# Spare PSUM banks for group 1 in the opening, splits in two pieces, and another end of a fused transformer layer

### What does this kernel compute?

```python
xn = layernorm(x)                                   # x: 8 x 256 x 128
qkv = xn @ Wqkv + bqkv                              # 16 heads of 8
q, k = rope(q), rope(k)
attn = softmax(q @ k.T / sqrt(8)) @ v @ Wout + bout
r = sigmoid(xn @ gate_w + gate_b)                   # 16 experts, top 2, normalised
moe = sum of the 2 chosen experts: (silu(xn @ wg) * (xn @ wu)) @ wd    # inner 64
shared = (silu(xn @ swg) * (xn @ swu)) @ swd
out = x + attn + (xn + shared + moe)
```

### Which lines change?

Group 1's transposes go into bank Y, its four rotary products into S2b, PV, S2a and Y, and group 0's values into S2a, at places in the opening ahead of the scores. ScalarE and VectorE read them there. The splits of batch 1 leave GpSimd's loop and stand ahead of it; those of the later batches are placed anew and are cut in two pieces around the weighting and rounding. At the end, the last two blocks put their scores for the exponentials into four banks (S2 and S1), all four heads ahead of the rest of the block; VectorE does the copy of PV for batch 6 and the last three hid_hi in ScalarE's place; and the last batch is copied, transposed and divided in two halves.

```diff
...
-    "G2a": {1: -4, 2: 4, 3: 12},
-    "G3a": {1: -2, 2: 6, 3: 15},
+    "G2a": {2: 4, 3: 12},
+    "G3a": {2: 6, 3: 15},
     "T1": {0: 5, 1: 9, 2: 13, 3: 17, 4: 21, 5: 25, 6: 29, 7: 32},
     "O1": {1: 10, 3: 19, 5: 27, 6: 31, 7: 33},
-    "G1": {1: -5, 2: 3, 3: 11},
-    "G4a": {0: -5, 1: -1, 2: 8, 3: 16},
+    "G1": {2: 3, 3: 11},
+    "G4a": {1: -1, 2: 8, 3: 16},
 }
 EARLY_B = {
     "G4b": {1: -4, 2: 4, 3: 12},
-    "G2b": {1: -3, 2: 5, 3: 13},
-    "G3b": {1: -1, 2: 8, 3: 16},
+    "G2b": {2: 5, 3: 13},
+    "G3b": {2: 8, 3: 16},
     "G5": {0: -6, 1: -2, 2: 7, 3: 15},
     "G6": {0: -5, 1: 2, 2: 9, 3: 17},
     "T2": {0: 6, 1: 10, 2: 14, 3: 18, 4: 22, 5: 26, 6: 30, 7: 33},
+    "T1b": {7: 31},
...
-    (0, 0, 1): -6, (0, 1, 1): -5,
-    (1, 0, 0): -2, (1, 0, 1): -1, (1, 1, 0): 0, (1, 1, 1): 2,
+    (1, 0, 0): -5, (1, 0, 1): -3, (1, 1, 0): -4, (1, 1, 1): -1,
...
+NO_MAXIMA = NBLK - LEAD
+FOUR_BANKS = NBLK - 2
+LAST_ROUNDINGS = NO_MAXIMA + CHLEAD - 1
...
+        ROPE_BANK = (S2[1], PV, S2[0], Y)
...
+        def exp_bank(head):
+            banks = S2 + S1 if head >= NQ * FOUR_BANKS else S2
+            return banks[head % len(banks)]
...
-                        for hg in range(2):
+                        for hg in range(2) if g < B - 1 else (1,):
...
+                elif kind == "T1b":
+                    pe.wait_ge(pv_half_copied, 1)
+                    take_b((kind, g))
+                    for t in range(SB):
+                        last = nc.tensor.transpose(FB[:, 2 * t * P:(2 * t + 1) * P], pv_sb[:, 0, t * P:(t + 1) * P], ident_sb[:])
+                    last.then_inc(fb_ready, 1)
...
+                if head < NQ * FOUR_BANKS + 2:
+                    if head >= 2:
+                        pe.wait_ge(exp_done, head - 1)
+                elif head < NQ * FOUR_BANKS + 4:
+                    pe.wait_ge(s1_read, len(S_USE))
+                else:
+                    pe.wait_ge(exp_done, head - 3)
...
+            def spare_transposes():
+                for t in range(NTB):
+                    pe.wait_ge(xn_ready, NTB + t + 1)
+                    last = nc.tensor.transpose(Y[:, t * P:(t + 1) * P], xn[:, 1, t, :], ident_sb[:])
+                last.then_inc(spare_x_ready, 1)
+            def spare_values():
+                pe.wait_ge(ld_wv, 16)
+                pe.wait_ge(fa_read, A_USE["G1", 0] + 1)
+                for t in range(NTB):
+                    last = nc.tensor.matmul(S2[0][:, t * P:(t + 1) * P], xT[:, 0, t * P:(t + 1) * P], wv_sb[:],
+                                            start=True, stop=True)
+                last.then_inc(spare_v_ready, 1)
+            def spare_rope(at):
+                if at == 0:
+                    pe.wait_ge(xlo_ready, 2)
+                if ROPE_BANK[at] is S2[0]:
+                    pe.wait_ge(spare_v_read, 1)
+                if ROPE_BANK[at] is Y:
+                    pe.wait_ge(spare_x_read, 1)
+                split_product(ROPE_BANK[at][:], wqk_hi[:, at, :], wqk_lo[:, at, :],
+                              xT_hi[:, 1], xT_lo[:, 1]).then_inc(spare_rope_ready, 1)
...
+            spare_transposes()
             fill_b("G4b", 0)
             for blk in range(FIRST, LAST + 1):
                 n, q = blk + CHLEAD, blk + LEAD
+                if FOUR_BANKS <= blk < NBLK:
+                    for i in range(NQ):
+                        exp_scores(blk, i)
                 for i in range(NQ):
                     if i == 1 and 0 <= blk - 1 < NBLK:
                         attend(blk - 1)
...
                     if i == 3:
                         for kind, g in late_a(blk):
                             fill_a(kind, g)
-                    if 0 <= blk < NBLK:
+                    if 0 <= blk < FOUR_BANKS:
                         exp_scores(blk, i)
                     if 0 <= q < NBLK:
                         max_scores(q, i)
                     if i == 0 and n < NCHUNKS:
                         up(n, "hg")
+                    if i == 2 and n == 0:
+                        spare_values()
+                    if i == 0 and n == 1:
+                        for at in range(4):
+                            spare_rope(at)
...
+                    act.wait_ge(spare_x_ready, 1)
+                    nc.scalar.activation(xT_hi[:, 1, :], Y[:], ACT.Copy)
+                    nc.scalar.activation(xT[:, 1, :], Y[:], ACT.Copy).then_inc(spare_x_read, 1)
...
+                    if i == 1 and blk == NBLK:
+                        act.wait_ge(pv_done, NBLK)
+                        act.wait_ge(pv_half_copied, 1)
+                        nc.scalar.activation(pv_sb[:, 1, :], PV[:, T:], ACT.Copy).then_inc(pv_copied, 1)
...
-                    if i == 2 and 0 <= n - 1 < NCHUNKS:
+                    if i == 2 and n == 0:
+                        act.wait_ge(spare_v_ready, 1)
+                        act.wait_ge(vx_const, 1)
+                        v = S2[0][:].rearrange("p (t a r d) -> p t a r d", t=NTB, r=2, d=D)
+                        nc.scalar.activation(vx[:, 0, :, 0, :, 0:D], v[:, :, :, 0, :], ACT.Copy)
+                        nc.scalar.activation(vx[:, 0, :, 1, :, 2 * D:3 * D], v[:, :, :, 1, :], ACT.Copy).then_inc(spare_v_read, 1)
+                    if i == 2 and 0 <= n - 1 < LAST_ROUNDINGS:
...
+            def read_spare_rope(w):
+                dve.wait_ge(parts_done[1], PARTS * (1 + w))
+                for half in range(2):
+                    at = 2 * w + half
+                    dve.wait_ge(spare_rope_ready, at + 1)
+                    nc.vector.scalar_tensor_tensor(rope[:, w, half, :], ROPE_BANK[at][:], bias_sb[:, at:at + 1],
+                                                   (cos_sb, sin_sb)[half][:], ALU.add, ALU.mult).then_inc(spare_rope_read, 1)
...
+            def attention_half(bank, hg):
+                both = bank[:].rearrange("p (t u a k) -> p t u a k", t=SB, u=2, k=2 * D)[:, :, hg]
+                rden_half = rden[:].rearrange("p (t u) a -> p t u a", u=2)[:, :, hg]
+                after(nc.vector.reciprocal(rden_half, both[:, :, :, D]))
+                attn_half = attn[:].rearrange("p t (u a d) -> p t u a d", u=2, d=D)[:, :, hg]
+                return nc.vector.tensor_tensor(attn_half, both[:, :, :, 0:D],
+                                               rden_half.unsqueeze(3).broadcast_to([P, SB, 2 * NQ, D]), ALU.mult)
+            def round_hidden(m):
+                dve.wait_ge(gu_weighted, m + 1)
+                dve.wait_ge(down_done, m - 1)
+                nc.vector.tensor_copy(hid_hi[:, m % 2, :], gu[:, m % 2, :]).then_inc(hid_hi_ready, 1)
...
+                    if i == 1 and blk == NO_MAXIMA:
+                        dve.wait_ge(pv_done, blk)
+                        dve.wait_ge(fa_ready, A_USE["T1", B - 3] + 1)
+                        nc.vector.tensor_copy(pv_sb[:].rearrange("p a t -> p (a t)"), PV[:]).then_inc(pv_copied, 1)
+                    if i == 1 and blk == NBLK - 2:
+                        dve.wait_ge(pv_done, blk)
+                        dve.wait_ge(fa_ready, A_USE["T1", B - 2] + 1)
+                        nc.vector.tensor_copy(pv_sb[:, 0, :], PV[:, 0:T]).then_inc(pv_half_copied, 1)
...
+                    if i == 2 and LAST_ROUNDINGS <= n - 1 < NCHUNKS:
+                        round_hidden(n - 1)
...
+            xt_low(1)
             pool.wait_ge(parts_done[0], 2 * PARTS)
+            for w in range(2):
+                split_batch(w, 0, 1, 0, SPLIT_STAGES)
...
-                        split_batch(w, g, slot)
+                        split_batch(w, g, slot, 0, SPLIT_PAUSE)
...
+                for (g, w, slot), at in SPLIT_BLOCK.items():
+                    if blk == at:
+                        split_batch(w, g, slot, SPLIT_PAUSE, SPLIT_STAGES)
...
```

More of the change, by code:

```diff
@@ L36 @@
 SPLIT_STAGES = 5
+SPLIT_PAUSE = 2
 PART_STAGES = (1, 3, 4)
@@ L229, in layer_kernel @@
         max_ld = [sem(f"max_ld{i}") for i in range(4)]
+        spare_x_ready, spare_x_read = sem("spare_x_ready"), sem("spare_x_read")
+        spare_v_ready, spare_v_read = sem("spare_v_ready"), sem("spare_v_read")
+        spare_rope_ready, spare_rope_read = sem("spare_rope_ready"), sem("spare_rope_read")
         md_ready = sem("md_ready")
         s1_ready, s1_read, s2_ready, exp_done = sem("s1_ready"), sem("s1_read"), sem("s2_ready"), sem("exp_done")
-        pv_done, pv_copied = sem("pv_done"), sem("pv_copied")
+        pv_done, pv_copied, pv_half_copied = sem("pv_done"), sem("pv_copied"), sem("pv_half_copied")
         fa_ready, fa_read, fb_ready, fb_read = sem("fa_ready"), sem("fa_read"), sem("fb_ready"), sem("fb_read")
@@ L441, in fill_b @@
                         pe.wait_ge(ld_gate, 16 * (1 + NTB))
-                    pe.wait_ge(fa_read, A_USE["G1", g] + 1)
+                    if g == 1:
+                        pe.wait_ge(spare_x_read, 1)
+                    else:
+                        pe.wait_ge(fa_read, A_USE["G1", g] + 1)
                     take_b((kind, g))
@@ L497, in exp_scores @@
                         pe.wait_ge(ld_kones, 32)
```

(65 more changed lines are left out.)

### What did one profiled run look like?

The page is one execution under the profiler, slowest core; times in us unless marked ns, Lnnn a source line. Parts: engine busy times, 40 slices in busy tenths (PEclk is TensorE's granted clock), DMA queues, the critical chain, the costliest instruction groups (busy, mean ns, idle before and its releaser), DMA issues.

```text
span 248.1 us, 4856 instructions
## 1 busy us (share of the span) xinstructions
PE 215.0 (87%) x1612; PEld 140.9 (57%) x1612; DVE 182.7 (74%) x400; ACT 141.9 (57%) x266; POOL 174.3 (70%) x254
## 2 busy tenths in 40 slices
PE   0474399869798999999998999999999999999973
PEld 0342255546465566666674566666766667675541
DVE  5987349958777687999976787998688878774301
ACT  2554322314565766676567476666676767667761
POOL 9184297599998757996966577879886774658622
PEclk9997769979999999999999999999999999999999
DMA  7925344520160276130565150405524640311101
GB/s 223 366 45 168 95 145 139 169 88 0 46 180 21 80 196 155 44 106 10 154 193 166 50 148 26 124 5 174 153 64 127 194 141 19 82 56 35 44 3 42
DMA packets 35954, 26.53 MB, mean 107 GB/s; under 512 B 4237, under 2 KB 30157, under 8 KB 35917
## 3 DMA queue, kind: packets, MB, share of 16 engines
q1 hardware_dynamic: 35224, 25.30, 34.4%
q10 hardware_dynamic: 704, 0.92, 1.0%
HBM read 18.53 MB, written 7.47 MB: 105 GB/s over the span
## 4 chain that ended last, share of the span: by engine, by line
PE 52%; POOL 19%; DVE 11%; issue 6%; DMA 4%; ACT 4%; SPq 3%; POOLq 0%; DVEq 0%; ACTq 0%
PE PV L515 9%; PE S2b L501 5%; POOL hid_lo L1002 4%; PE S2a L501 4%; PE S1a L487 3%; PE S1b L487 3%; POOL gu L986 3%; PE Y L374 3%; PE FB L374 3%; PE FB L376 2%; PE FB L375 2%; PE FA L374 2%; PE Y L375 2%; PE Y L376 2%; PE FA L376 2%
## 5 line engine op out<-in xcount | busy, mean ns | idle before, releaser
L1002 POOL TENSOR_TENSOR hid_lo<-gu,hid_hi 128x512 fp32r<-128x512 f32 (+1 forms) x36 | 46.1, 1281 | 25.5 <-ACT hid_hi L694 25.5
L661 ACT ACTIVATE probs<-S2b 128x512 f32<-128x512 f32 x64 | 38.2, 596 | 30.1 <-PE S2b L501 29.9
L886 DVE TENSOR_REDUCE mx<-S1a 128x2 f32<-128x512 f32 x65 | 44.4, 684 | 10.4 <-PE S1a L487 10.4
L886 DVE TENSOR_REDUCE mx<-S1b 128x2 f32<-128x512 f32 x63 | 43.0, 683 | 7.7 <-PE S1b L487 7.6
L661 ACT ACTIVATE probs<-S2a 128x512 f32<-128x512 f32 x64 | 38.4, 599 | 12.7 <-PE S2a L501 10.6
L986 POOL TENSOR_TENSOR gu<-gu,wbc 128x512 f32<-128x512 f32 x32 | 41.1, 1285 | 6.0 <-DVE gu L876 4.2
L515 PE MATMUL PV<-probs,vx 128*32 128x256 f32 x512 | 34.9, 384 | 1.7 <-ACT probs L661 1.7
L694 ACT ACTIVATE hid_hi<-gu 128x512 fp32r<-128x512 f32 (+1 forms) x36 | 22.7, 632 | 21.3 <-POOL gu L986 19.4
L895 DVE SCALAR_TENSOR_TENSOR th<-th,FA 128x512 f32<-128x512 f32 (+1 forms) x36 | 24.6, 682 | 10.8 <-ACT th L673 10.2
L673 ACT ACTIVATE th<-FA 128x512 f32<-128x512 f32 (+1 forms) x36 | 21.5, 598 | 17.0 <-PE FA L376 16.6
L876 DVE TENSOR_TENSOR gu<-FB,th 128x512 f32<-128x512 f32 (+1 forms) x36 | 24.6, 683 | 8.4 <-PE FB L376 8.3
(11 more groups left out here) (129 smaller groups left out, 435.3 us busy)
## 6 DMA issues: line engine op xcount, KB each, us to landing
wbc<-route_w SPq DMA_DIRECT2D x64, 128.0 KB, 3.0
q_hat<-q_parts SPq DMA_DIRECT2D x32, 96.0 KB, 2.6
k_hat<-k_parts SPq DMA_DIRECT2D x32, 96.0 KB, 2.7
k_parts<-parts SPq DMA_DIRECT2D x8, 192.0 KB, 2.1
q_parts<-parts SPq DMA_DIRECT2D x8, 192.0 KB, 2.2
x_sb<-in_x SPq DMA_DIRECT2D x4, 256.0 KB, 4.1
q_parts<-parts SPq DMA_DIRECT2D x8, 128.0 KB, 2.1
k_parts<-parts SPq DMA_DIRECT2D x8, 128.0 KB, 2.1
```

What stands on the lines that cost most here:

```text
L661: nc.scalar.activation(probs[:, head % (2 * NQ), :], S2[head % 2][:], ACT.Exp, scale=SCALE).then_inc(exp_done, 1)
L886: nc.vector.tensor_reduce(mx[:, (q // QB) % 2, (q // 2) % 2, :, q % 2, i], S1[use % 2][:].rearrange("p (t s) -> p t s", t=SB), axis=AX.X, ...
L1002: nc.gpsimd.tensor_tensor(hid_lo[0:rows, m % 2, :], gu[0:rows, m % 2, :], hid_hi[0:rows, m % 2, :].bitcast(f32), ALU.subtract).then_inc(hi ...
```

### How long did it take before?

| what | us |
|---|---|
| median of 3 runs | 248.81 (248.80 to 249.73) |
| the profiled execution's own time | 249.88 |
| its span | 248.1 |
| PE, DVE, POOL, ACT busy | 215.0, 182.7, 174.3, 141.9 |
| PE busy in 16 to 32, then in 50 to 60 | 7.11, 7.65 |
| granted PE clock in 28 to 32, 32 to 36, 36 to 50 | 0.60, 0.55, 1.00 |
| PE busy in 100 to 140, then in 140 to 180 | 38.01, 39.62 |
| PE busy in 180 to 215, then in 215 to 232 | 35.00, 17.00 |
| PE busy in 232 to 236, 236 to 240, 240 to 244 | 3.85, 3.00, 2.67 |

### What did the forecast say?

TensorE was taken to set the pace from 100 us to 234 us, leaving only opening and drain: 248.8 less 2.9 (opening), 1.0 (four banks) and 0.9 (last batch's end) gave 244.0 us, range 241.0 to 247.3.

### What happened to the run time?

Run time went down by 1.5%.

The changed kernel takes 245.12 us (median, 244.36 to 246.43) against 248.81: the ratio is 0.985, with a 95% interval of 0.980 to 0.990. The two differ because the profiled execution of the kernel before (249.88 us) lay 1.07 us above its median, and that of the changed kernel only 0.16 above. So what follows is read from traces that part by 0.9 us more than the medians do.

A forecast was written before the change was run, and what follows sets the result against it.

The forecast's parts named there:

- What bounds the kernel: TensorE 95% busy or more from 100 us to 234 us, so microseconds can come only from the opening and the drain.
- the largest stall: In the opening, TensorE's wait of 2.22 us before the down product at 53.19 us, released by hid_lo.
- The opening, 2.9 us: gu of chunk 3 still begins near 47 us, down product at 50.3 us instead of 53.19: about 2.9 us gained.
- The router transpose: In the opening, the transpose of 26.51 us queues behind four rotary products and comes about 2.5 us later.
- The feared case: Router transpose 5 us later, wbc loads and score tiles slip too; opening loses 2 us net, drain returns 2: near 249 us.
- The drain, 1.9 us: At the end, four banks give about 1 us, and the smaller copy, transposes, reciprocal and product about 0.9 us.
- Four banks: In the drain, TensorE waits for exponentials in two banks between 236 and 240 us; four should give about 1 us.
- The halves of the last batch: At the end, copy of PV (0.61 us) and transposes (0.67 us) halve, reciprocal and product shrink: about 0.9 us.
- The moves to VectorE: Work moved from ScalarE to VectorE adds nothing where VectorE idles.
- The total, 244.0 us: Whole kernel: 244.0 us, range 241.0 to 247.3; chance of faster by over 0.5% 0.87.

### Why the prediction came near in total and missed a step of the opening

The 3.7 us have two causes, and each part of the change was run alone. With the new opening and the old end the kernel took 247.39 us against 249.94 for the kernel before on the same chip, a mean ratio of 0.992; with the old opening and the new end 247.62 us, also 0.992; the whole change has 0.985. The opening gains because GpSimd does the splits of group 1 earlier: with the spare banks kept and these four splits put back, the kernel was no faster than with the new end alone. The end gains because TensorE waits less for exponentials (0.97 us) and the last batch is handled in halves (0.67 us). By the ratios the opening is worth about 2.0 us. In the two traces it is 2.86, and the drain, the stretch from PV of block 28 to the end, 1.74.

Some names are needed. A split is GpSimd's cutting of rotated queries or keys into bf16 parts, 3.3 us. gu is the product that GpSimd weights with wbc, the routing weights loaded from DRAM, for each feed-forward chunk; GpSimd then makes its low part hid_lo, which the down product of TensorE needs.

**What bounds the kernel.** It was said that TensorE is full from 100 us to the drain, so that only opening and drain can give time. That held: the lead was 2.71 us at block 7 (106 us) and 2.86 at block 28 (226 us). The wait of 2.22 us before the down product of block -1 was called the largest stall; in the same trace TensorE waited 2.33 us before the values and 3.55 us before an up product:

```profile
...
21.90 0.62 PE L374 MATMUL FB<-xT_hi,wu_hi 128*64 128x512 f32 x1 [3.55 <-ACT sig L613]
...
```

**The opening, 2.9 us.** The step behind this number failed. It said that gu of chunk 3 would still begin near 47 us, held by its wbc load, so that the down product of block -1 would start at 50.3 us instead of 53.19. It started at 51.52, because gu began only at 48.19, and no load held it: GpSimd was busy 3.5 to 3.8 of every 4 us from 32 to 52 us. Three of the four splits of group 1 had moved in front of that gu. The forecast had taken them off the late part of GpSimd's queue and not put them into the early part. So the down product was 1.67 us early, not 2.9. By PV of block 0 only 0.41 us of that was left, since TensorE waited 1.83 us for VectorE's maxima where it had waited 0.69: three routing operations of VectorE (tsel, wsel and wtok) took 2.55 us together against 1.58 before, and the two long ones (1.08 and 1.19 us) ran beside GpSimd's gu and hid_lo. What made the traces' 2.86 us came afterwards, from what the forecast had not counted. The kernel before had a split in block 0 and one in block 2, and TensorE waited 1.17 and 0.77 us for hid_lo behind them; those waits are gone. That the trace's lead ended at the forecast's number was luck.

The number itself was also high by about 0.9 us. The forecast took time off the median of the kernel before (248.81 us) but read the waits from an execution that took 249.88. In another execution of the same opening, that of the kernel with the new end alone, the three waits for hid_lo came to 3.17 us instead of 4.16.

What carries the opening's gain is therefore when GpSimd splits. The spare banks let it: VectorE wrote the rotary results of group 1 from 38.14 to 51.74 us before and from 28.41 to 31.12 after. No run moved the splits forward without the banks. With the banks kept and all four splits of group 1 back at blocks -2, -1, 0 and 2, the kernel took 247.73 us, a ratio of 0.991, no better than the new end alone, and its PV of block 28 came at 229.45 us against 228.85 before. With only the two key splits back, at blocks 0 and 2, it took 244.78 us (0.980) and lost nothing. From gu of chunk 3 to PV of block 3 it takes 31.6 us with one split in between, 32.5 with two, 35.0 with four, and 35.4 in the kernel before with four, all at a granted clock of 0.58 to 0.63 from 52 to 56 us: 0.9 us for the second split and about 1.25 for each of the next two. An early split uses time in which GpSimd would otherwise stand idle in front of the wbc load; it stood idle there for 4.02 us with all four late. Only the splits of group 1 were moved within the loop; those of groups 2 and 3 keep their places and are only cut in two. Cutting the splits in two is no part of the gain: with each whole (and two banks at the end), the lead at block 28 was 4.2 us. Four late splits beside the spare banks lose another 0.9 us between blocks 3 and 28 (147.39 us against 146.47 before). TensorE waits there 1.13 us for ScalarE's xT at 81.17 us and 0.84 us for the load of the maxima into q_hat at 94.51; what delays these was not followed up.

**The router transpose.** It was said to come 2.5 us later, behind the four rotary products. It came 1.7 us later (28.18 against 26.51), and hardly for them: with the products placed behind it, it started at 28.38 us, since it waits until VectorE's gu of chunk 0 has freed bank FB. That gu slipped from 25.69 to 27.21 us. Nearly all of these 1.52 us are three operations of VectorE that took longer while GpSimd was busy with the work moved forward: rest 1.15 us instead of 0.42, tsel 0.45 instead of 0.17 and wtok 0.67 instead of 0.22, together 1.46. The delay did no harm that the trace shows: the gu of chunk 1 on GpSimd did not wait for its load, but stood at 34.71 behind a split. The feared case, in which this transpose comes 5 us later and the loads slip with it, did not occur; the chain over these loads was not tested by itself.

**The drain, 1.9 us.** Measured 1.74, the same to 0.01 us with the new end alone. Four banks were put at 1.0 us and gave 0.97: with two banks again, the stretch from PV of block 28 to that of block 31 took 11.34 us against 10.37. The halves of the last batch were put at 0.9 and gave 0.67 (5.21 to 4.54 us from the last PV to the last addition). The forecast halved the copy of PV and the transposes, but half the elements did not take half the time: the copy took 0.39 us instead of 0.60, the reciprocal 0.26 instead of 0.36 and the product 0.29 instead of 0.42, and the transposes 0.44 instead of 0.65, together 0.65 us. The moves to VectorE were put at nothing and leave 0.10; no run had them alone.

**The total, 244.0 us.** Measured 245.12. Of the 1.1 us between them, 0.9 is the opening (2.9 forecast, about 2.0 by the medians once the drain's 1.74 is taken off) and 0.2 the drain. The span of the profiled executions fell by 4.6 us, near the sum of 4.8, because the kernel before was profiled in an execution 1.07 us above its median. Executions of the changed kernel lay between 244.4 and 246.4. In kernels with one split behind gu of chunk 3, the stretch from that gu to PV of block 3 took 29.9 and 30.0 us where the granted clock from 52 to 56 us was 1.00, and 31.6 and 31.9 where it was 0.63 and 0.50. That is 1.6 us and more between nearly the same openings, and the likeliest source of the spread; it was not shown run by run.

### What carries over to other kernels?

When work leaves a late stretch of an in-order queue, write down where it goes and what stands behind it there: here three splits of 3.3 us in front of a weighting (gu of chunk 3) put the down product behind it 1.2 us later than forecast. Before moving work forward, find the wait of that engine that the change does not shorten (here for the load of routing weights near 47 us), and fill the idle time ahead of it. What goes beyond that delays the work behind: with one split fewer in front the weighting began 1.4 us earlier, and the kernel was no slower. When savings are read from a trace, see whether that execution lies above the median they are taken from. A free bank is worth what it lets another engine begin, so test it with that engine's order put back.

### What did the runs show of the hardware?

Some of VectorE's operations with two inputs from SBUF took longer when GpSimd was working as they began. The same subtraction of 128x256 (rest) took 0.42 us in the kernel before, with GpSimd idle, and 1.15 us in the changed kernel, where it began while GpSimd's xT_lo ran; the addition that makes wtok took 0.67 us where it took 0.22 with GpSimd idle. The rest at 17.49 us, which began 0.15 us ahead of xT_lo, kept its 0.41 us. In the changed kernel's timeline of VectorE:

```profile
...
17.49 0.41 DVE L271 TENSOR_TENSOR rest<-rope,parts 128x256 f32<-128x256 f32 x1
18.16 1.15 DVE L271 TENSOR_TENSOR rest<-rope,parts 128x256 f32<-128x256 f32 x1 [0.26 <-ACT parts L717]
...
26.62 0.67 DVE L867 TENSOR_TENSOR wtok<-wsel 128x64 f32<-128x64 f32 x1
...
```

The two long ones end right after GpSimd's operation: xT_lo ran from 17.64 to 19.03 us, rest ended at 19.31; GpSimd's parts ended at 27.21, wtok at 27.29. This is the contention that the Trainium skill, "GPSIMD Engine Reference", section 1, Specifications, names for VectorE instructions with two SBUF inputs; the trace agrees for these operations (1.15 us against 0.42, 0.67 against 0.22).

Rounding gu to hid_hi took 0.43 us on VectorE at the end of the changed kernel and 0.63 on ScalarE in the kernel before.

The granted clock of TensorE dropped after waits of over 2 us in the opening. In the changed kernel it waited 2.18 us ahead of the down product at 51.52 us, and from 53.38 on its 512-column products took 0.63 us, against 0.39 at the full clock; the clock of 52 to 56 us reads 0.63. In the kernel with whole splits the waits of 2.02 and 2.06 us lay before the down products at 34.89 and 47.02 us; there the clock read 0.83 from 32 to 36 us, 0.50 from 36 to 40, 0.57 from 48 to 52, and 1.00 from 52 to 56. After waits of 1.08 us (45.04 us in the changed kernel) and 1.10 us (52.95 us with the router transpose first) it read 1.00. The levels are 1.2 and 2.4 GHz; the Trainium skill, "TensorE: Matmul & The Clock Gate", Part 1, has the idle state at half rate, and the trace agrees with its 0.50 from 36 to 40 us.
